# A Perceiver block: layer norm applied before the transpose, and another order of products and PSUM banks behind the loop

### What does this kernel compute?

```python
# x is 128 x 256, ctx is 12544 x 256, everything float32; 16 heads of 16 in the second step
x = x + softmax(layernorm(x) @ ctx.T) @ ctx            # cross attention, no scale
h = layernorm(x)
q, k, v = split(h @ w_attn + b_attn)                   # causal self attention
x = x + (softmax(mask(q @ k.T / 4)) @ v) @ w_proj + b_proj
h = layernorm(x)
x = x + h @ W.T + b + (h @ V_r) @ C.T                  # linear layer with a low-rank part
```

### Which lines change?

The layer norm subtracts the mean and multiplies by rstd in one VectorE operation for each half, and TensorE transposes the halves with the identity. TensorE waits for both copied halves before it uses them, in the loop's start and before q and k. Both halves of k are formed, then both of q, and the head scores wait for all of them. The bias of v is added by a product of a row of ones with b_v, so VectorE only copies v. The four turns of exponentials have four banks of their own, and the other results behind the loop are put in other banks. Behind the head scores, TensorE's order is changed: the first inverse is spread before the first weighing, and the products with the centred residual are made between the last weighings.

```diff
         def _(pe):
             def turn_normed(n):
-                pe.wait_ge(centred_ready, n + 1)
-                pe.wait_ge(rstd_diag_ready, n + 1)
                 for c in range(DC):
-                    pe.matmul(turn[c][:, 0:P], centred[:, c * P:(c + 1) * P], rstd_diag[:],
-                              start=True, stop=True).then_inc(turned, 1)
+                    pe.wait_ge(normed_ready, DC * n + c + 1)
+                    pe.transpose(turn[c][:, 0:P], normed[:, c * P:(c + 1) * P], ident[:]).then_inc(turned, 1)
...
-                        if s == 0 and t == 0 and c == 1:
-                            pe.wait_ge(turn_copied, 1)
...
+            pe.wait_ge(turn_copied, 1)
             pe.wait_ge(turn_copied_first, 1)
             for s in range(STEPS + LAG):
...
+            pe.wait_ge(turn_copied, 2)
             pe.wait_ge(turn_copied_first, 2)
-            for n in [DC, 0, DC + 1, 1]:
-                if n == 1:
+            for n in [*range(DC, 2 * DC), *range(DC)]:
+                if n == DC + 1:
                     pe.wait_ge(wffn_ready, 1)
...
-                    if n == DC and c == 1:
-                        pe.wait_ge(turn_copied, 2)
...
+            pe.wait_ge(k_copied, 1)
+            pe.matmul(v_ps[:, 0:D], ones[:], bv_sb[:], start=True, stop=False, skip_group_check=True)
+            pe.wait_ge(k_copied, DC)
+            pe.wait_ge(q_copied, DC)
             for m in range(HM):
-                pe.wait_ge(k_copied, m // 2 + 1)
-                pe.wait_ge(q_copied, m // 2 + 1)
                 for j in range(GROUPS):
...
             turn_exps(0)
             keep_warm(WARM_TURNS[0], exp_t_ps[1][:])
             turn_exps(1)
+            keep_warm(WARM_TURNS[1], exp_t_ps[2][:])
+            turn_exps(2)
             pe.matmul(x2_ps[:, 0:D], ident[:], x1_bias[:], start=True, stop=False, skip_group_check=True)
-            pe.wait_ge(x1_bias_centred_ready, 1)
             pe.wait_ge(v_copied, 2)
-            for c in range(DC):
-                pe.matmul(x2_t_ps[c][:, 0:P], x1_bias_centred[:, c * P:(c + 1) * P], ident[:], start=True, stop=False,
-                          skip_group_check=True)
-            turn_exps(2)
+            spread_inverse(0)
             weigh_values(0)
-            keep_warm(WARM_TURNS[1], exp_t_ps[3][:])
             turn_exps(3)
             weigh_values(1)
-            spread_inverse(0)
+            spread_inverse(1)
+            pe.wait_ge(x1_bias_centred_ready, 1)
+            pe.matmul(x2_t_ps[0][:, 0:P], x1_bias_centred[:, 0:P], ident[:], start=True, stop=False,
+                      skip_group_check=True)
             weigh_values(2)
-            spread_inverse(1)
+            pe.matmul(x2_t_ps[1][:, 0:P], x1_bias_centred[:, P:D], ident[:], start=True, stop=False,
+                      skip_group_check=True)
             weigh_values(3)
...
             pe.wait_ge(y_t_ready, 1)
+            project_turned(0, 0)
             project(0)
-            project_turned(0, 0)
             project_turned(1, 0)
...
-                dve.tensor_scalar(centred[:], src, mean_var[:, 0:1], None, ALU.subtract).then_inc(centred_ready, 1)
                 dve.wait_ge(rstd_ready, n + 1)
-                dve.tensor_scalar(rstd_diag[:], ident[:], rstd[:, 0:1], None, ALU.mult).then_inc(rstd_diag_ready, 1)
+                for c in range(DC):
+                    half = slice(c * P, (c + 1) * P)
+                    dve.tensor_scalar(normed[:, half], src[:, half], mean_var[:, 0:1], rstd[:, 0:1],
+                                      ALU.subtract, ALU.mult).then_inc(normed_ready, 1)
...
             for e in range(2):
-                dve.tensor_tensor(v_pad[:, :, e, :, e * HD:(e + 1) * HD], v_view[:, :, e], bv_view[:, :, e],
-                                  ALU.add).then_inc(v_copied, 1)
-            copy_exp_t(0)
+                dve.tensor_copy(v_pad[:, :, e, :, e * HD:(e + 1) * HD], v_view[:, :, e]).then_inc(v_copied, 1)
             dve.wait_ge(head_exp_ready, 2)
             link(dve.tensor_reduce(head_sums[:, 0, 1, :], head_exp[:, 1], AX_X, ALU.add))
+            copy_exp_t(0)
             invert_sums(0)
```

More of the change, by code:

```diff
@@ L73, in perceiver_kernel @@
         x3 = sb("x3", [P, D])
-        centred = sb("centred", [P, D])
-        rstd_diag = sb("rstd_diag", [P, P])
+        normed = sb("normed", [P, D])
         normed_t = sb("normed_t", [P, DC, P])
@@ L93, in perceiver_kernel @@
         warm = sb("warm", [P, P], BF16)
+        ones = sb("ones", [1, P])
         in_head = sb("in_head", [P, P // HD])
@@ L98, in perceiver_kernel @@
         wv_sb = sb("wv_sb", [P, DC, D])
-        bv_sb = sb("bv_sb", [P, D])
+        bv_sb = sb("bv_sb", [1, D])
         wproj_sb = sb("wproj_sb", [P, DC, D])
@@ L134, in perceiver_kernel @@
         low_rank_ps = bank[7]
[L135 to L139, removed]
+        q_ps, k_ps, v_ps = [bank[6], bank[2]], [bank[5], bank[7]], bank[5]
+        exp_t_ps = [bank[7], bank[6], bank[0], bank[1]]
+        inv_ps = [bank[5], bank[6]]
+        y_t_ps = [bank[2], bank[4]]
+        x2_ps, x2_t_ps, ffn_ps = bank[3], [bank[7], bank[0]], bank[1]
         x_landed = sem("x_landed")
@@ L154, in perceiver_kernel @@
         rstd_ready = sem("rstd_ready")
-        centred_ready = sem("centred_ready")
-        rstd_diag_ready = sem("rstd_diag_ready")
+        normed_ready = sem("normed_ready")
         turned = sem("turned")
@@ L200, in perceiver_kernel @@
         out_stored = sem("out_stored")
-        weights = [(wqk_sb, w_qk), (bqk_sb, b_qk), (wv_sb, w_v), (bv_sb, b_v.to_broadcast([P, D])),
+        weights = [(wqk_sb, w_qk), (bqk_sb, b_qk), (wv_sb, w_v), (bv_sb, b_v),
                    (wproj_sb, w_proj), (bproj_sb, b_proj.to_broadcast([P, D])), (wffn_sb, w_ffn), (bffn_sb, b_ffn.to_broadcast([P, D])),
                    (vr_sb, v_r), (ct_sb, c_t)]
-        NCONSTS = 5
-        WARM_START, WARM_X, WARM_QUERY, WARM_EXPS, WARM_TURNS = 4, 3, 1, 5, (2, 2)
+        NCONSTS = 6
+        WARM_START, WARM_X, WARM_QUERY, WARM_EXPS, WARM_TURNS = 4, 3, 1, 5, (2, 3)
         block = ctx.enter_context(nc.Block())
@@ L255, in _ @@
             pool.memset(minus_half[:], -0.5).then_inc(consts_ready, 1)
+            pool.memset(ones[:], 1.0).then_inc(consts_ready, 1)
             pool.wait_ge(pool_step, 4)
@@ L396, in values @@
             def values(c):
-                return pe.matmul(v_ps[:, 0:D], normed_t[:, c, :], wv_sb[:, c, :], start=(c == 0),
+                return pe.matmul(v_ps[:, 0:D], normed_t[:, c, :], wv_sb[:, c, :], start=False,
                                  stop=(c == DC - 1), skip_group_check=True)
+            pe.wait_ge(k_copied, 1)
+            pe.matmul(v_ps[:, 0:D], ones[:], bv_sb[:], start=True, stop=False, skip_group_check=True)
+            pe.wait_ge(k_copied, DC)
+            pe.wait_ge(q_copied, DC)
             for m in range(HM):
-                pe.wait_ge(k_copied, m // 2 + 1)
-                pe.wait_ge(q_copied, m // 2 + 1)
                 for j in range(GROUPS):
@@ L601, in _ @@
             dve.wait_ge(eps_ready, 2)
-            dve.wait_ge(consts_ready, NCONSTS)
             dve.wait_ge(x_landed, 16)
@@ L648, in _ @@
                     normalize(s - 1)
+            dve.wait_ge(consts_ready, NCONSTS)
             dve.tensor_reduce(parity[:], in_head[:].rearrange("p (h e) -> p e h", e=2), AX_X, ALU.add)\
@@ L709, in _ @@
             v_view = v_ps[:, 0:D].rearrange("p (c e m d) -> p c e m d", c=DC, e=2, d=HD)
-            bv_view = bv_sb[:].rearrange("p (c e m d) -> p c e m d", c=DC, e=2, d=HD)
             for e in range(2):
-                dve.tensor_tensor(v_pad[:, :, e, :, e * HD:(e + 1) * HD], v_view[:, :, e], bv_view[:, :, e],
-                                  ALU.add).then_inc(v_copied, 1)
-            copy_exp_t(0)
+                dve.tensor_copy(v_pad[:, :, e, :, e * HD:(e + 1) * HD], v_view[:, :, e]).then_inc(v_copied, 1)
             dve.wait_ge(head_exp_ready, 2)
             link(dve.tensor_reduce(head_sums[:, 0, 1, :], head_exp[:, 1], AX_X, ALU.add))
+            copy_exp_t(0)
             invert_sums(0)
```

### Where does the old version spend its time?

How to read it: one execution, slowest core, us unless ns; L and a number is a source line. 1 busy time by engine, 2 the same in 40 slices (tenths; PEclk the granted TensorE clock), 3 DMA queues, 4 the chain that set the end, 5 groups by cost and what they waited for, 6 DMA issues and landing times.

```text
span 105.3 us, 2285 instructions
## 1 busy us (share of the span) xinstructions
PE 100.6 (95%) x757; PEld 88.2 (84%) x757; DVE 76.6 (73%) x217; ACT 72.7 (69%) x267; POOL 62.8 (60%) x44
## 2 busy tenths in 40 slices
PE   6799999999999999999999999999999999999990
PEld 1289999999999999999999999999999958857660
DVE  0513999978897778977778877778879865699431
ACT  4019999779997788777798777797779507399220
POOL 6406999959999767866668866668868020000020
PEclk9999999999999999999999999999999999999999
DMA  3999999999999999999999999981000000000001
GB/s 72 331 408 417 417 404 409 400 412 406 412 403 406 408 411 409 409 411 400 412 406 415 403 408 406 378 304 40 0 0 0 6 0 0 0 0 6 0 0 50
DMA packets 8746, 27.86 MB, mean 265 GB/s; under 512 B 1120, under 2 KB 1824, under 8 KB 8736
## 3 DMA queue, kind: packets, MB, share of 16 engines
q1 hardware_dynamic: 8736, 27.73, 67.3%
HBM read 27.59 MB, written 0.13 MB: 263 GB/s over the span
## 4 chain that ended last, share of the span: by engine, by line
PE 75%; issue 15%; DVE 3%; DMA 2%; POOL 1%; POOLq 1%; DVEq 0%
PE bank L312 42%; PE bank L324 20%; PE bank L327 10%; DMA x<-x_dram 2%; PE bank L333 1%; POOL rstd L274 1%; DVE bn L583 1%; PE bank L336 1%; PE bank L296 1%; POOLq L58 1%; DVE rstd_diag L590 1%; DVE x L731 0%; DVE x L659 0%; DVE mean_var L584 0%; PE bank L343 0%
## 5 line engine op out<-in xcount | busy, mean ns | idle before, releaser
L282 POOL TENSOR_TENSOR rows_split<-rows_ring,rows_split 128x1024 fp32r<-128x1024 f32 (+1 forms) x25 | 58.4, 2334 | 18.2 <-ACT rows_split L492 18.2
L312 PE MATMUL bank<-query_t,cols_ring 128*128 128x128 f32 x392 | 47.7, 275 | 0.0
L312 PEld LDWEIGHTS bank<-query_t,cols_ring 128*128 128x128 f32 x392 | 45.7, 192 | 1.4 <-ACT query_t L483 0.3
L503 ACT ACTIVATE bank<-bank,neg_max 128x128 f32<-128x128 f32 x98 | 33.1, 338 | 11.3 <-DVE neg_max L620 11.0
L324 PE MATMUL bank<-rows_split,probs 128*128 128x512 f32 x92 | 34.9, 414 | 0.0
L492 ACT CAST rows_split<-rows_ring 128x1024 fp32r<-128x1024 f32 (+1 forms) x25 | 25.9, 1034 | 3.6 <-DMA rows_ring<-ctx_rows_dram 3.0
L637 DVE SCALAR_TENSOR_TENSOR probs<-bank,inv_sums,probs 128x128 fp32r<-128x128 f32 x98 | 27.6, 344 | 0.9
L327 PE MATMUL bank<-rows_split,probs 128*128 128x256 f32 x92 | 25.6, 279 | 0.0
L620 DVE TENSOR_REDUCE neg_max<-bank 128x4 f32<-128x512 f32 (+1 forms) x25 | 16.9, 675 | 11.9 <-PE bank L312 11.6
L324 PEld LDWEIGHTS bank<-rows_split,probs 128*128 128x128 f32 x92 | 17.4, 189 | 3.0
L503 ACT ACTIVATION_READ_ACCUMULATOR bank<-bank,neg_max 128x1 f32 x98 | 19.8, 202 | 0.0
(11 more groups left out here) (90 smaller groups left out, 65.8 us busy)
## 6 DMA issues: line engine op xcount, KB each, us to landing
cols_ring<-ctx_cols_dram SPq DMA_DIRECT2D x24, 512.0 KB, 14.8
rows_ring<-ctx_rows_dram SPq DMA_DIRECT2D x24, 512.0 KB, 15.3
wqk_sb<-w_qk_dram SPq DMA_DIRECT2D x1, 512.0 KB, 9.9
cols_ring<-ctx_cols_dram SPq DMA_DIRECT2D x1, 256.0 KB, 10.9
rows_ring<-ctx_rows_dram SPq DMA_DIRECT2D x1, 256.0 KB, 10.4
wv_sb<-w_v_dram SPq DMA_DIRECT2D x1, 256.0 KB, 10.3
wproj_sb<-w_proj_dram SPq DMA_DIRECT2D x1, 256.0 KB, 10.2
wffn_sb<-w_ffn_dram SPq DMA_DIRECT2D x1, 256.0 KB, 9.7
```

Of the source, the lines that this page charges most:

```text
L282: pool.tensor_tensor(rows_split[:, b, 0:n, 1, :], rows_ring[:, slot * STEP:slot * STEP + n, :], rows_split[:, b, 0:n, 0, :].bitcast(F32), ...
L312: last = pe.matmul(into[:, t * P:(t + 1) * P], cols_ring[:, slot * STEP + t, c, :], query_t[:, c, :], start=(c == 0), stop=(c == DC - 1))
L503: last = act.activation(on[:, t * P:(t + 1) * P], on[:, t * P:(t + 1) * P], ACT.Exp, bias=neg_max[:, b, t:t + 1], accum_out=sums[:, b, t:t ...
```

### What were the times without the change?

| What | Value |
|---|---|
| Time, median of three runs | 107.48 us (107.33 to 107.7) |
| The profiled execution | 107.33 us, its span 105.3 us |
| PE busy | 100.6 us (95%), 757 instructions |
| DVE busy | 76.6 us (73%), 217 instructions |
| ACT busy | 72.7 us (69%), 267 instructions |
| POOL busy | 62.8 us (60%), 44 instructions |
| DMA | 27.86 MB, mean 265 GB/s |
| Granted TensorE clock | full in all slices |

### Did it help?

The edit cost 0.98% of the run time.

The changed kernel takes 108.68 us (median of 4 runs, 108.2 to 108.91) beside 107.41 us for the kernel before in the same comparison. The ratio is 1.0098, 95% interval 1.0072 to 1.0125: 1.05 us slower (0.0098 x 107.4), with 0.77 to 1.34 as bounds. The forecast was 108.5 us with a range of 107.8 to 109.1. The profiled execution took 108.57 us, its span 106.6 us beside 105.3; the granted clock is full in both.

The account below looks back on a forecast made before the run. The 18 us behind the loop, one chain through TensorE, VectorE and ScalarE, were to decide, the loop itself nothing. The terms 0.5 + 0.1 + 0.3 + 0.2 - 0.1 = 1.0 us gave 108.5 us, range 107.8 to 109.1.

Parts of the forecast that it names:

- The wait of the head scores: Head scores behind the loop: all sixteen wait for all four copies, so their end moves from 91.16 to about 91.6, 0.5 us.
- Two VectorE operations behind rstd and the wait for both halves: Normalization and q and k products behind the loop: two operations for one and a wait, less shorter transposes, 0.1 us more.
- The loop's start: Start of the context loop: waiting for both halves of the turned query and one-pass transposes roughly cancel, 0 expected.
- The first spreading ahead of the last turn: Tail: with the first inverse's spreading ahead, the last turn of exponentials starts at 97.3 instead of 97.00, 0.3 us.
- The 0.1 us given back by warm products, the copy of v and the banks: Behind the loop: dropped warm products, plain copy of v and four distinct banks give back perhaps 0.1 us.
- The residual products behind the last turn: Tail behind the last turn: first spreading gone (0.42), two products with the centred residual add 0.6, net 0.2 us.
- The strongest way to the other side: Scores unbroken in half the time, moved spreading hidden, removed warm products and cheaper transposes bring 107.2 us; chance of faster 0.08.

### Why was the prediction right, and which of its terms were off?

The cause of the slower time, shown by putting things back: two delays on the one chain of work behind the loop. One is the wait of the head scores for all four copies of q and k, 0.43 us. The other, 0.62 us, is TensorE's new order of turns (transposes of exponentials), spreadings (products that lay out the inverse sums), weighings (products of exponentials with v) and products with the centred residual. With both put back in the changed kernel the ratio to the kernel before is 0.9987 (0.997 to 1.0004), where the changed kernel has 1.0098 (1.0072 to 1.0125). The PSUM banks and the place of one VectorE copy were put back together with the order; what is shown of the order by itself is the 0.35 us that one moved line gave back.

- **The wait of the head scores, forecast 0.5 us.** Put alone into the kernel before, it gives 1.0038 (1.0014 to 1.0063), which is 0.41 us, and moves the first product of v from 3.28 to 3.73 us behind the first product of q and k. Taken out of the changed kernel, with the order of q and k put back, it brings the store 0.45 us earlier. The reasoning held: the first half of the scores had run while the second half of q and k was being copied, and the first maximum needs all parts of a head group.
- **Two VectorE operations behind rstd and the wait for both halves, forecast 0.1 us.** From the end of the loop's sum to the first product of q and k it was 0.02 us more (3.24 beside 3.22). This term was too large. Behind rstd the path did grow by 0.12 us: from the operation that applies rstd to the first product it takes 1.25 us before (86.56 to 87.81) and 1.37 after (86.66 to 88.03). But rstd itself came 0.10 us earlier, which the forecast had missed; the last section has the reason.
- **The loop's start, forecast 0.** From the first statistics of x to the first score of the loop it takes 2.97 us before (2.99 to 5.96) and 3.05 after (3.09 to 6.14). These 0.08 us are no fixed price of the new layer norm: in the changed kernel the two transposes there took 0.69 us, and in the kernel with both delays put back, whose instructions are the same up to that point, they took 0.49 and the whole stretch 2.85. From the loop's first score to its last sum the eight profiled kernels differ by up to 0.58 us (78.35 to 78.93) although their loops are the same, so traces cannot show a loss of 0.08 here, and the time with both delays put back shows none.
- **The first spreading ahead of the last turn, forecast 0.3 us.** The last turn came 0.33 us later behind the first one (3.90 beside 3.57), 0.64 us after its exponentials were ready. With this one line moved behind the second weighing the turn began 0.07 us behind its exponentials, 0.58 us earlier, and the store came 0.35 us earlier; the ratio was 1.0055, where the changed kernel makes 1.0089 against the same executions of the kernel before. The size was right.
- **The 0.1 us given back by warm products, the copy of v and the banks.** The warm products were not dropped, as the forecast had it, but moved: three ahead of the third turn instead of two ahead of the last. In the kernel before the last turn began behind those two, 0.30 us after its exponentials, and with the spreading moved away as well the last turn came 0.24 us earlier behind the first one than in the kernel before (3.33 beside 3.57). So something was given back, and more than 0.1, but the 0.3 forecast for the last turn had already left the warm products out of its sum: it was counted twice. The plain copy of v takes 0.48 us, as the addition did. No run tried the banks alone.
- **The residual products behind the last turn, forecast 0.2 us net.** The stretch from the last turn to the projection grew by 0.27 us. The estimate of 0.6 for the two products was low: without them the stretch shrank by 0.78, of which 0.56 is the product that stood between two weighings and 0.22 the one behind a spreading. The 0.42 that the first spreading was to free was low by nearly as much, since it too had stood between two weighings. What is left is one more full product beside another, 0.22, and 0.05 from the turn to the weighing behind it (0.58 beside 0.53). The net came out near because the two errors nearly cancel.

The terms as measured behind the loop, 0.43 + 0.02 + 0.33 + 0.27, make 1.05 us, within the 0.77 to 1.34 that the times allow. The forecast had 0.5 + 0.1 + 0.3 + 0.2 - 0.1 = 1.0: the paths were right, but 0.07 too much for the scores and 0.08 for the layer norm stood against 0.10 too little in the tail and a gift counted twice. That the total came so near is partly luck.

The strongest way to the other side, that the tail would hide the moved spreading and warm products and transposes would pay, did not happen. After the last turn TensorE waited for no other engine, and the moved spreading was not hidden: the turn began 0.64 us after its exponentials.

A weighing uses tiles of 32 columns, a full product all 128, and a full product costs 0.56 us between two weighings but 0.22 beside another full one. The new order has no more such changes between the last turn and the projection than the old one had, so they explain the price of a product there, not the loss. The price fits a rule of the Trainium skill, "TensorEngine Tiling (Array Packing)", section Key Properties: changing the tiling mode drains TensorE. The trace agrees: 0.20 us pass with no weight load between the last 32-column load of a weighing and the next full load (the load at 100.00 us of the kernel without the residual products, idle for 0.20), while two weighings in a row follow each other without such a pause.

### What carries over to other kernels?

On a chain that runs once, with each engine waiting for another, look at what the last-arriving operand has in front of it in its engine's order: moving one product of 0.42 us behind a turn whose operand was ready gave 0.35 us. Splitting a wait by halves is worth the work done in between (0.43 us here), and a wait merged for simplicity gives it back. A product of full width between narrow tiles costs more than beside another full one (0.56 us against 0.22 here), so group them by shape or put them where TensorE waits anyway; the grouping itself was not tried as a change of its own. A product that only fills a wait is not free either when the next operand arrives before it is through: behind two of them the last turn of the kernel before began 0.30 us late, and where none stood it began 0.07 us late.

### What did the runs show of the hardware that was not expected?

GpSimd's power, on 128 values, was slower while VectorE subtracted the mean in SBUF beside it. The view of its line in the kernel before, and then in the changed kernel, which has no such subtraction (durations in ns: least, median, most of the three):

```profile
L274 POOL TENSOR_TENSOR rstd<-mean_var,minus_half x3: 548/642/727, 3.8 to 102.0; 128x1 f32<-128x1 f32 x3
```

```profile
L274 POOL TENSOR_TENSOR rstd<-mean_var,minus_half x3: 548/555/557, 3.9 to 103.3; 128x1 f32<-128x1 f32 x3
```

The 727 ns are the second layer norm's, with the subtraction (85.75 to 86.10) beside the power (85.80 to 86.53); the third layer norm has none beside it, and takes 548 in the same trace. From the loop's sum to the VectorE operation behind rstd it is 1.97 us in the kernel before (84.59 to 86.56) and 1.87 in the changed one (84.79 to 86.66). The kernel before with only the scores' wait changed has the subtraction too, and shows the slow powers again (547, 639 and 727 ns, 1.96 us for the same path); all six profiled kernels with the new layer norm show 0.55 to 0.56 us for every power. So work that looks free because it runs in parallel seems to have cost 0.10 us of the chain. No kernel with the subtraction alone moved was tried, so its part in this is read from the traces and not shown. The Trainium skill, "SBUF — State Buffer", section SBUF: two separate sides, states that VectorE and GpSimd share a pair of ports under an exclusive lock, which a VectorE operation takes if it runs in a two-port mode or has two inputs in SBUF, and that the one that comes second is blocked until the first has finished. The longer power agrees with that in direction: it grew by 0.18 us, with 0.30 of the subtraction beside it. Which mode the subtraction ran in, no trace here shows.
